# Attention statistics on one core: two heads in three stretches of scores, and one head's row sums joined by a transfer

## The chip, the core and the metric

The kernel runs on one core of a Trainium2 chip. The metric is the device time of one execution in microseconds; the profiled execution has a trace beside it. Five engines work side by side, each in the order of its own list of instructions, and wait for one another by semaphores: PE (TensorE, matrix products; PEld is its loading of weights), DVE (VectorE), ACT (ScalarE), POOL (GpSimd) and SP (SyncE, which here only issues transfers).

## The reference

The inputs are x and a context kv, (8, 512, 1024) each, and three 512 x 512 weights with biases. There are 16 heads of 32 channels in each of 8 batches, so 128 heads in all.

```python
q = einsum('oc,bct->bot', Wq, x) + bq        # k and v from kv in the same way
attn = softmax((q * scale) @ k, axis=-1)     # 1024 x 1024 for each head
mean = attn @ v
ex2  = attn @ (v * v)
std  = sqrt(relu(ex2 - mean * mean))
out  = (instance_norm(x, mask) * std + mean) * mask
```

## The kernel before, in words

`project` computes q, k and v for all batches and parks them in HBM (the first 543 us). `attend` then works through 32 groups of 4 heads (128 channels). Groups 0 to 2 are written out, groups 3 to 30 are one loop, group 31 is written out with an end of its own.

A head is 8 tiles of 128 keys by 1024 queries, each tile in two halves. Each head passes through these steps:

- **Max jobs** (`max_job`, two heads ahead): 16 matmuls of q by k into `qk_max`, which has four banks. DVE takes the maximum of each (`take_max`, line 151), and after 16 of them `take_rows` turns the maxima into a row that SP copies into `q_sb` (`load_maxrow`). Job n writes the bank of job n - 4 and so waits for that maximum.
- **Scores** (`scores`, line 1007): 16 matmuls into `score`, three banks; the row of maxima is subtracted in the matmul itself. ACT takes the exponential of each (`exp`, line 1085) into `probs`, which holds two heads.
- **Products** (`products`, line 1019): `probs` times v and v squared, 8 matmuls for 4 tiles, summed in one bank `pv`. ACT copies it out (`take_pv`), SP regroups it by channel (`regroup`).
- **Row sums**: DVE adds tiles 0 to 2 (`add_first`, line 1192, one call for each half of the queries), POOL adds tiles 3 to 7 (`add_last`, four additions) and then both (`total`, line 1366) into `added`. For a whole group, PE joins the 128 partitions with a matmul by ones (`sums`, line 1033) into two banks of `qk_max`.

The rest of a group (inverse of the sums, variance, root, normalised x) is done one to two groups later: `invert` on DVE, `divide`, `variance`, `times_std` and `plus_mean` on POOL, `mean_squared`, `relu`, `normalise`, `root` on ACT, and transfers on SP (`sums_to_queries`, `recip_to_channels`, `store_out`, `load_x`).

The order on each engine is written out by hand. On PE, each head has two phases of 4 tiles: 8 max jobs and 8 scores in turn (a stretch of scores), then the products of the phase before. So PE goes through four stretches and four runs of 8 products for two heads. The table `TILES` holds the phases, and every engine's `body(g)` loops over heads and phases.

Of the kernel before, what the change touches and what calls it, by code (L numbers as in the profile page):

```python
# [26 lines left out]
ALU = mybir.AluOpType  # L27
# [24 lines left out]
class Maxima:  # L52
# [7 lines left out]
    SUM_PAIR = 0  # L60
    HI, LO, MAX, HALVES = 0, 8, 16, 32

    def __init__(self, nc, ctx, T, scratch):
        GH = self.GH
        self.KT = T // P
        self.scratch = scratch
        self.nc = nc

        def sb(name, shape, dt):
            return ctx.enter_context(nc.sbuf_tensor(name, shape, dt))  # L70

        def psum(name, shape):
# [8 lines left out]
        self.maxima = sb("maxima", [P, self.HALVES + 2 * self.KT], F32)  # L81
# [62 lines left out]
    def take_max(self, dve, g, j, n):  # L144

        head = 4 * g + j
        dve.wait_ge(self.max_ready, self.JOBS * head + n + 1)
        if n == 0:
            wait(dve, self.rows_done, head)
        at = self.HALVES + n  # L150
        dve.tensor_reduce(self.maxima[:, at:at + 1], self.qk_max[:, (n // 2 + 1) % 2, n % 2, :], AX_X,  # L151
                          ALU.max).then_inc(self.max_taken, 1)

    def take_rows(self, dve, g, j):
# [3 lines left out]
        halves = self.maxima[:, self.HALVES:self.HALVES + 2 * KT].rearrange("p (n o) -> p n o", o=2)  # L158
# [22 lines left out]
def bank_of(i):  # L181

    return i % TILES_PER_PHASE % 3


def before_in_bank(i):

    at = i - 1
    while bank_of(at % TILES_PER_GROUP) != bank_of(i):
        at -= 1  # L190
    return at
# [558 lines left out]
def attend(nc, x, out, scratch, sum_rows, recip_rows, norm_ab, mx):  # L750
# [13 lines left out]
    with ExitStack() as ctx:  # L764
# [40 lines left out]
        totalled = sem("totalled")  # L805
# [46 lines left out]
        ALONE = 2  # L852
        HEADS = GH * NG
# [16 lines left out]

        def has_head(g, j):

            return not (is_last(g) and j >= GH)
# [4 lines left out]
        def score_at(g, j, i):  # L878

            n = i % TILES_PER_PHASE - 3  # L880
            if is_last(g) and j >= ALONE and 0 <= n < 4:
                return qk_max[:, n // 2, n % 2, :]
            return score[:, bank_of(i), :]

        def pair_of(j):

            return (last5, sum_sb)[j - LATE]

# [4 lines left out]
        def _(sp):  # L893
# [69 lines left out]

            def body(g):
                for j in range(GH):
# [29 lines left out]
        def _(pe):  # L995
            def scores(g, j, kt, half):
                if kt == 0 and half == 0:
                    pe.wait_ge(maxrow_in[j], 64 * (g + 1))
                i = 2 * KT * j + 2 * kt + half
                n = i % TILES_PER_PHASE  # L1000
                if is_last(g) and j >= ALONE:
                    if n == 3:
                        pe.wait_ge(max_taken, JOBS * HEADS)
                    pe.wait_ge(probs_ready, TILES_PER_GROUP * g + (i - 5 if n == 7 else i - n))
                else:
                    wait(pe, probs_ready, TILES_PER_GROUP * g + before_in_bank(i) + 1)
# [3 lines left out]
            def products(g, j, p):  # L1010

                head = 4 * g + j
                pe.wait_ge(probs_ready, 2 * KT * head + 2 * TILES[p][-1] + 2)
                if p == 0:
                    pe.wait_ge(vsq_ready, 2 * (head + 1))
                    wait(pe, pv_taken, head)
                for kt in TILES[p]:
# [3 lines left out]
                mm.then_inc(pv_done, 1)  # L1021

            def sums(f, jobs):

                late = is_last(f)
                pe.wait_ge(totalled, 4 * f + (LATE if late else GH))
                pe.wait_ge(max_taken, jobs)
                for half, cols in enumerate(halves()):
# [3 lines left out]
                    for h in range(GH):  # L1032
                        mm = pe.matmul(qk_max[h * HD:(h + 1) * HD, mx.SUM_PAIR, half, :], ones[:, :],  # L1033
                                       added[:, h, cols], start=True, stop=not late or h < LATE)
                    if late:
                        for h in range(LATE, GH):
                            mm = pe.matmul(qk_max[h * HD:(h + 1) * HD, mx.SUM_PAIR, half, :], ones[:, :],
                                           pair_of(h)[:, cols], start=False, stop=True)
                    mm.then_inc(sums_ready, 1)

            def body(g):
                for j in range(GH):
                    head = 4 * g + j
                    for p in range(PHASES):
# [6 lines left out]
                        if p:  # L1051
                            products(g, j, p - 1)
                        elif j:
                            products(g, j - 1, PHASES - 1)
                        elif exists(g - 1):
                            products(g - 1, GH - 1, PHASES - 1)
# [4 lines left out]
            products(LAST, GH - 1, PHASES - 1)  # L1061
# [3 lines left out]
        def _(act):  # L1065
# [9 lines left out]
            def exp(g, j, kt):  # L1075
                head = 4 * g + j
                if kt == 0:
                    wait(act, pv_done, PHASES * (head - 1))
                    late = head - 1 - (4 * LAST + LATE) if is_last(g) else 0
                    wait(act, totalled, head - 1 - max(late, 0))  # L1080
                    wait(act, late_total, 2 * late)
# [12 lines left out]
            def take_sums(f):  # L1094
                wait(act, sums_stored, 16 * f)
                for half, cols in enumerate(halves()):
                    act.wait_ge(sums_ready, 2 * f + half + 1)
                    act.activation(sum_sb[:, cols], qk_max[:, mx.SUM_PAIR, half, :], ACT.Copy
# [43 lines left out]

            def body(g):
                for j in range(GH):
# [38 lines left out]
        def _(dve):  # L1183
            def add_first(g, j, half):
# [4 lines left out]
                late = head - 1 - (4 * LAST + LATE) if is_last(g) else 0  # L1189
                if half == 0:  # L1190
                    wait(dve, totalled, head - 1 - max(late, 0))
# [97 lines left out]

            def body(g):  # L1290
                for j in range(GH):
# [52 lines left out]
        def _(pool):  # L1344
            def add_last(g, j, n):


                head, kt = 4 * g + j, n + 4
                pool.wait_ge(probs_ready, 2 * KT * head + 2 * kt + 2)
                if n == 0:  # L1350
                    wait(pool, totalled, head)
                    pool.tensor_tensor(last5[:, :], probs[:, j % 2, 3, :], probs[:, j % 2, 4, :], ALU.add  # L1352
                                       ).then_inc(last_added, 1)
                else:
                    pool.wait_ge(last_added, 4 * head + n)
                    pool.tensor_tensor(last5[:, :], last5[:, :], probs[:, j % 2, kt, :], ALU.add  # L1356
                                       ).then_inc(last_added, 1)

            def total(g, j):
# [3 lines left out]
                pool.wait_ge(first_added, 2 * head + 2)  # L1363
                if j == 0:
                    wait(pool, sums_ready, 2 * g)
                pool.tensor_tensor(added[:, j, :], last5[:, :], first3[:, j % 2, :], ALU.add).then_inc(totalled, 1)  # L1366

            def add_pair(j):

                pool.wait_ge(totalled, 4 * LAST + LATE)  # L1370
# [26 lines left out]

            def body(g):
                for j in range(GH):
# [71 lines left out]
```

## Time and profile before

| | us |
|---|---|
| median of 3 runs (2547.1 to 2548.02) | 2547.97 |
| the profiled execution | 2546.23 |
| its span in the trace | 2544.4 |
| PE busy | 2519.1 |
| DVE busy | 2115.1 |
| POOL busy | 1874.9 |
| ACT busy | 1635.3 |

The span runs from the first instruction of the trace to the last. Busy time is the union of an engine's instructions, without register, branch, semaphore and DMA-issuing instructions. Matmuls overlap one another in the trace, so distances are read from start to start. The granted clock of PE was 0.998 of full speed over the whole span.

### The profile page before, as it was taken

How to read it: one execution, taken by the hardware profiler on the slowest of the kernel's cores; microseconds unless marked ns; L12 is line 12 of the kernel's file. 1: busy time of each engine (PE TensorE's matmuls, PEld its weight loads, DVE VectorE, ACT ScalarE, POOL GpSimd, SP SyncE). 2: the span in 40 equal slices, each digit the busy share in tenths (PEclk: the TensorE clock that was granted, in tenths of full speed). 3: DMA queues.
4: the chain of work that ended last, by engine and by line, in shares of the span. 5: the costliest groups of instructions: out<-in, count | busy, mean ns of one | idle time of the engine just before them, and what ended most of it. 6: DMA issues, size and time to landing. Idle time of an engine off the chain costs nothing.

```text
span 2544.4 us, 46944 instructions
## 1 busy us (share of the span) xinstructions
PE 2519.1 (99%) x11016; PEld 1465.7 (58%) x11016; DVE 2115.1 (83%) x3337; ACT 1635.3 (64%) x2997; POOL 1874.9 (74%) x795
## 2 busy tenths in 40 slices
PE   8999999999999999999999999999999999999997
PEld 7888888865555555555555555555555555555553
DVE  7555555579999999999999999999999999999997
ACT  5333333236777777777777777777777777777776
POOL 1000000027899999999999999999999999999997
PEclk9999999999999999999999999999999999999999
DMA  8666666632334333333334333343333343333332
GB/s 294 235 229 222 228 231 227 219 112 77 98 106 106 101 101 101 106 104 101 101 102 107 106 108 104 102 108 101 101 101 101 105 106 105 103 103 103 103 104 80
DMA packets 221086, 327.68 MB, mean 129 GB/s; under 512 B 88892, under 2 KB 141116, under 8 KB 221048
## 3 DMA queue, kind: packets, MB, share of 16 engines
q1 hardware_dynamic: 221048, 327.23, 43.6%
q8 instruction: 18, 0.29, 0.0%
q14 instruction: 20, 0.16, 0.0%
HBM read 190.55 MB, written 101.94 MB: 115 GB/s over the span
## 4 chain that ended last, share of the span: by engine, by line
PE 76%; DVE 1%; POOL 1%; issue 0%; ACT 0%; POOLq 0%; DVEq 0%; ACTq 0%
PE pv L1019 35%; PE qk_max L141 20%; PE score L1007 18%; PE qk_max L1033 2%; DVE maxima L151 0%; POOL last L1356 0%; POOL mean_ L1381 0%; POOL last L1352 0%; DVE probs L1257 0%; POOL added L1366 0%; POOL x_sb L1392 0%; ACT probs L1085 0%; DVE first L1192 0%; POOL x_sb L1396 0%; DVE probs L1239 0%
## 5 line engine op out<-in xcount | busy, mean ns | idle before, releaser
L151 DVE TENSOR_REDUCE maxima<-qk_max 128x1 f32<-128x512 f32 x2048 | 1249.1, 682 | 147.8 <-PE qk_max L141 137.5
L1085 ACT ACTIVATE probs<-score 128x512 f32<-128x512 f32 x2032 | 1022.9, 623 | 236.6 <-PE score L1007 229.6
L1019 PE MATMUL pv<-probs,vv_sb 128*64 128x512 f32 x4096 | 935.1, 598 | 0.0
L1356 POOL TENSOR_TENSOR last<-last,probs 128x1024 f32<-128x1024 f32 x378 | 901.3, 2384 | 32.4
L141 PE MATMUL qk_max<-k_sb,q_sb 97*128 97x512 f32 x2048 | 835.6, 409 | 1.9 <-PEq L212 1.2
L1007 PE MATMUL score<-q_sb,k_sb 99*128 99x512 f32 x2032 | 806.6, 398 | 0.8 <-ACT probs L1085 0.8
L1352 POOL TENSOR_TENSOR last<-probs 128x1024 f32<-128x1024 f32 x126 | 299.6, 2378 | 594.4 <-ACT probs L1085 594.4
L1019 PEld LDWEIGHTS pv<-probs,vv_sb 128*64 128x64 f32 x4096 | 271.3, 136 | 526.1 <-issue 480.3
L141 PEld LDWEIGHTS qk_max<-k_sb,q_sb 97*128 97x128 f32 x2048 | 387.9, 189 | 282.2 <-issue 204.5
L1192 DVE TENSOR_REDUCE first<-probs 128x512 f32<-128x1536 f32 x256 | 484.8, 1895 | 3.7 <-ACT probs L1085 3.7
L1007 PEld LDWEIGHTS score<-q_sb,k_sb 99*128 99x128 f32 x2032 | 385.6, 190 | 107.6 <-ACT probs L1085 33.8
L1366 POOL TENSOR_TENSOR added<-last,first 128x1024 f32<-128x1024 f32 x126 | 299.9, 2380 | 22.0 <-POOL last L1356 20.9
L471 ACT ACTIVATE out_hi<-proj,bqk 128x512 fp32r<-128x512 f32 x128 | 88.0, 689 | 249.2 <-PE proj L699 221.0
L1092 ACT ACTIVATE pv_sb<-pv 128x512 f32<-128x512 f32 x128 | 76.7, 599 | 251.1 <-PE pv L1019 251.1
L582 DVE SCALAR_TENSOR_TENSOR out_lo<-proj,bqk,out_hi 128x512 fp32r<-128x512 f32 x128 | 95.9, 750 | 145.8 <-ACT out_hi L471 145.7
L699 PE MATMUL proj<-in_hi,w_hi 128*128 128x512 f32 x512 | 200.9, 392 | 6.9 <-DVE in_lo L529 6.1
L699 PE MATMUL proj<-in_hi,w_lo 128*128 128x512 f32 x512 | 200.3, 391 | 0.0
L699 PE MATMUL proj<-in_lo,w_hi 128*128 128x512 f32 x512 | 200.2, 391 | 0.0
L699 PEld LDWEIGHTS proj<-in_hi,w_hi 128*128 128x128 f32 x512 | 96.8, 189 | 28.2 <-issue 7.1
L590 DVE TENSOR_TENSOR v_sb<-proj,bv_sb 128x512 f32<-128x512 f32 x64 | 44.3, 692 | 82.4 <-PE proj L699 70.1
L699 PEld LDWEIGHTS proj<-in_hi,w_lo 128*128 128x128 f32 x512 | 96.7, 189 | 20.6
L699 PEld LDWEIGHTS proj<-in_lo,w_hi 128*128 128x128 f32 x512 | 96.8, 189 | 20.0
(97 smaller groups left out, 1732.6 us busy)
## 6 DMA issues: line engine op xcount, KB each, us to landing
q_sb<-q_hi SPq DMA_DIRECT2D x256, 128.0 KB
k_sb<-k_hi SPq DMA_DIRECT2D x256, 128.0 KB
q_hi<-out_hi SPq DMA_DIRECT2D x32, 512.0 KB, 2.7
q_lo<-out_lo SPq DMA_DIRECT2D x32, 512.0 KB, 4.0
k_hi<-out_hi SPq DMA_DIRECT2D x32, 512.0 KB, 2.7
k_lo<-out_lo SPq DMA_DIRECT2D x32, 512.0 KB, 3.5
v_rows<-v_sb SPq DMA_DIRECT2D x64, 256.0 KB, 3.3
k_sb<-k_lo SPq DMA_DIRECT2D x128, 128.0 KB
```

The lines of the kernel that those rows point to most:

```text
L141: pe.matmul(self.qk_max[:, (t + 1) % 2, half, :], self.q_sb[0:self.MAX_ROW, s, t * P:(t + 1) * P], self.k_sb[0:self.MAX_ROW, s, cols], sta ...
L151: dve.tensor_reduce(self.maxima[:, at:at + 1], self.qk_max[:, (n // 2 + 1) % 2, n % 2, :], AX_X, ALU.max).then_inc(self.max_taken, 1)
L471: act.activation(out_hi[:, o % 2, half * HALF:(half + 1) * HALF], ps[t % BANKS][:, :], ACT.Identity, bias=bqk[:, n, o:o + 1]).then_inc(out ...
L582: dve.scalar_tensor_tensor(out_lo[:, o % 2, cols], ps[t % BANKS][:, :], bqk[:, n, o:o + 1], out_hi[:, o % 2, cols].bitcast(F32), ALU.add, ...
L699: mm = pe.matmul(ps[t % BANKS][:, :], lhsT, rhs, start=(n == 0), stop=(n == len(pairs) - 1))
L1007: pe.matmul(score_at(g, j, i), k_sb[0:ROWS, j, kt * P:(kt + 1) * P], q_sb[0:ROWS, j, halves()[half]], start=True, stop=True).then_inc(scor ...
L1019: mm = pe.matmul(pv[64 * half:64 * half + 64, :], vv_sb[:, j, kt, :], probs[:, j % 2, kt, cols], start=(kt == 0), stop=(kt == KT - 1))
L1085: act.activation(probs[:, j % 2, kt, cols], score_at(g, j, i), ACT.Exp, scale=SCALE).then_inc(probs_ready, 1)
L1192: dve.tensor_reduce(first3[:, j % 2, cols], probs[:, j % 2, 0:3, cols].rearrange("p k q -> p q k"), AX_X, ALU.add).then_inc(first_added, 1)
L1352: pool.tensor_tensor(last5[:, :], probs[:, j % 2, 3, :], probs[:, j % 2, 4, :], ALU.add).then_inc(last_added, 1)
L1356: pool.tensor_tensor(last5[:, :], last5[:, :], probs[:, j % 2, kt, :], ALU.add).then_inc(last_added, 1)
L1366: pool.tensor_tensor(added[:, j, :], last5[:, :], first3[:, j % 2, :], ALU.add).then_inc(totalled, 1)
```

## The change

Groups 1 to 30 get bodies of their own on every engine (`body_by_fives`); groups 0 and 31 keep the old ones. Two heads are one sequence of 16 tiles, cut into stretches of 5, 6 and 5 tiles (`BURSTS`). Behind each stretch stands one run of products (`STRETCHES`: which head, from which tile to which): 4 tiles, 8 tiles, 4 tiles. Three things go with it:

- A stretch can span two heads, so the maxima of two heads have separate places (`maxima` gets 32 columns for them instead of 16, and `take_max` waits for the rows of the head before last).
- The join of sums uses the other pair of banks of `qk_max` (`sums_pair`), and stands behind the second stretch.
- Head 2 of each group (`BY_DMA`), in all groups but the last: POOL adds its tiles 3 to 7 straight into `added`, and a transfer issued by POOL adds DVE's part onto it. Each head has its own semaphore `totalled`.

The orders of `relu`, `normalise`, `root`, `take_pv`, `square_v` on ACT, of `take_rows`, `add_first`, `invert` on DVE and of the transfers on SP are new; the instructions are the same ones.

```diff
+BURSTS = ((0, 5), (5, 11), (11, 16), (16, 21), (21, 27), (27, 32))
+STRETCHES = ((-1, 4, 8), (0, 0, 8), (1, 0, 4), (1, 4, 8), (2, 0, 8), (3, 0, 4))
...
+        def by_fives(g):
+            return not isinstance(g, int) or 0 < g < LAST
+        def sums_pair(f):
+            return 1 if by_fives(f) and by_fives(f + 1) or f == 0 else 0
...
@@ SP
+            def body_by_fives(g):
+                if not exists(g - 2):
+                    sp.wait_ge(mx.v_stored, B * (C // P) * 32)
+                mx.load_maxrow(sp, g, 1)
+                load_head(g, 3)
+                regroup(g - 1)
+                load_head(g, 4)
+                mx.load_maxrow(sp, g, 2)
+                sums_to_queries(g - 1)
+                mx.load_maxrow(sp, g, 3)
+                load_head(g, 5)
+                recip_to_channels(g - 1)
+                load_head(g, 6)
+                if exists(g - 2):
+                    store_out(g - 2)
+                load_x(g - 1)
+                mx.load_maxrow(sp, g, 4)
...
@@ PE
+            def body_by_fives(g):
+                for n, (first, end) in enumerate(BURSTS):
+                    for i in range(2 * first, 2 * end):
+                        j, at = i // JOBS, i % JOBS
+                        if j == 1 and at == 8:
+                            pe.wait_ge(sums_taken, 2 * g)
+                        mx.max_job(pe, g, j + 2, at)
+                        scores(g, j, at // 2, at % 2)
+                    j, first, end = STRETCHES[n]
+                    products(g if j >= 0 else g - 1, j % GH, range(first, end))
+                    if n == 1:
+                        sums(g - 1, JOBS * (4 * g + 2) + 2 * BURSTS[1][1])
...
@@ ACT, behind the exps of stretch n
+                    if n == 0:
+                        if exists(g - 2):
+                            mean_squared(g - 2)
+                        square_v(g, 1)
+                        take_pv(g - 1, GH - 1)
+                    if n == 1:
+                        if exists(g - 2):
+                            relu(g - 2)
+                            normalise(g - 2)
+                            root(g - 2)
+                        take_pv(g, 0)
+                        take_sums(g - 1)
...
@@ DVE
+            def body_by_fives(g):
+                for n, (first, end) in enumerate(BURSTS):
+                    for i in range(2 * first, 2 * end):
+                        mx.take_max(dve, g, i // JOBS + 2, i % JOBS)
+                    if n % 3:
+                        mx.take_rows(dve, g, 2 * (n // 3) + n % 3 + 1)
+                    if n % 3 < 2:
+                        add_first(g, 2 * (n // 3), n % 3)
+                    if n % 3 > 0:
+                        add_first(g, 2 * (n // 3) + 1, n % 3 - 1)
+                    if n == 3:
+                        invert(g - 1)
+                    if n == 4:
+                        take_ab(g - 1)
...
@@ POOL, total
+                if j == BY_DMA:
+                    pool.dma_start(added[:, j, :], first3[:, j % 2, :], accum_op=ALU.add).then_inc(totalled[j], 16)
+                    return
```

On PE, around the join of sums in group 2 (`pv` are the products, `qk_max<-added,ones` the join), the order before has:

```order
L1007 MATMUL score<-q_sb,k_sb 128x512
L1019 MATMUL pv<-probs,vv_sb 64x512 x8
L1033 MATMUL qk_max<-added,ones 32x512 x8
L141 MATMUL qk_max<-k_sb,q_sb 128x512
L1007 MATMUL score<-q_sb,k_sb 128x512
```

and now, at the same join:

```order
L1054 MATMUL score<-q_sb,k_sb 128x512
L1066 MATMUL pv<-probs,vv_sb 64x512 x16
L1081 MATMUL qk_max<-added,ones 32x512 x8
L140 MATMUL qk_max<-k_sb,q_sb 128x512
L1054 MATMUL score<-q_sb,k_sb 128x512
```

The run of products ahead of the join is twice as long; it holds a whole head.

On DVE, from the first stretch of a group on (`maxima<-qk_max` are the maxima, `first<-probs` is `add_first`, lines 159 to 172 are `take_rows`), the order before has:

```order
L151 TENSOR_REDUCE maxima<-qk_max 128x1 x8
L1192 TENSOR_REDUCE first<-probs 128x512
L151 TENSOR_REDUCE maxima<-qk_max 128x1 x8
L159 TENSOR_REDUCE maxima<-maxima 128x8
L160 TENSOR_REDUCE maxima<-maxima 128x8
L165 TENSOR_REDUCE maxima<-maxima 128x8
L172 STREAM_TRANSPOSE turned<-maxima 128x32
L1192 TENSOR_REDUCE first<-probs 128x512
```

and now, through the first three stretches of a group:

```order
L150 TENSOR_REDUCE maxima<-qk_max 128x1 x10
L1282 TENSOR_REDUCE first<-probs 128x512
L150 TENSOR_REDUCE maxima<-qk_max 128x1 x12
L159 TENSOR_REDUCE maxima<-maxima 128x8
L160 TENSOR_REDUCE maxima<-maxima 128x8
L165 TENSOR_REDUCE maxima<-maxima 128x8
L172 STREAM_TRANSPOSE turned<-maxima 128x32
L1282 TENSOR_REDUCE first<-probs 128x512 x2
L150 TENSOR_REDUCE maxima<-qk_max 128x1 x10
L159 TENSOR_REDUCE maxima<-maxima 128x8
L160 TENSOR_REDUCE maxima<-maxima 128x8
L165 TENSOR_REDUCE maxima<-maxima 128x8
```

Runs of 8, 8, 8, 8 maxima became runs of 10, 12, 10; the rows of a head are made behind the second and the third, and two `add_first` stand behind the second.

On POOL, around head 2's total (`last` is POOL's own sum, `first` is DVE's part), the order before has:

```order
L1352 TENSOR_TENSOR last<-probs 128x1024
L1356 TENSOR_TENSOR last<-last,probs 128x1024 x3
L1366 TENSOR_TENSOR added<-last,first 128x1024
L1381 TENSOR_TENSOR mean_<-mean_raw,recip 128x1024
L1382 TENSOR_TENSOR sq<-sq_raw,recip 128x1024
```

and now:

```order
L1463 TENSOR_TENSOR added<-probs 128x1024
L1467 TENSOR_TENSOR added<-added,probs 128x1024 x3
L1475 DMA added<-first 128x1024
L1495 TENSOR_TENSOR mean_<-mean_raw,recip 128x1024
L1496 TENSOR_TENSOR sq<-sq_raw,recip 128x1024
```

The fifth addition is a transfer, and the four ahead of it write `added`.

## Rows read from the trace of the kernel before

**Rows 1.** The page's head: span, and PE's busy time, share, instructions.
```profile
span 2544.4 us, 46944 instructions
...
PE 2519.1 (99%) x11016; PEld 1465.7 (58%) x11016; DVE 2115.1 (83%) x3337; ACT 1635.3 (64%) x2997; POOL 1874.9 (74%) x795
```

**Rows 2.** Windows: busy time (and instructions) of each engine, 30 groups.
```profile
617.19:2482.06 1864.87, 1864.87 (x8163) 967.38 (x8161) 1701.34 (x2761) 1342.18 (x2546) 1770.20 (x747) 1.00 0.39 103
```

**Rows 3.** Timeline of PE: start, length; one stretch, its products, the next stretch.
```profile
1519.46 0.50 PE L141 MATMUL qk_max<-k_sb,q_sb 97*128 97x512 f32 x1
1519.81 0.39 PE L1007 MATMUL score<-q_sb,k_sb 99*128 99x512 f32 x1
...
1523.08 0.39 PE L1007 MATMUL score<-q_sb,k_sb 99*128 99x512 f32 x1
1523.40 3.65 PE L1019 MATMUL pv<-probs,vv_sb 128*64 128x512 f32 x16
1526.98 0.50 PE L141 MATMUL qk_max<-k_sb,q_sb 97*128 97x512 f32 x1
```

**Rows 4.** Timeline of PE at the end: 16 products (32 records), last join.
```profile
2519.28 7.09 PE L1019 MATMUL pv<-probs,vv_sb 128*64 128x512 f32 x32
2526.30 1.48 PE L1033 MATMUL qk_max<-added,ones 128*32 128x512 f32 x10
```

**Rows 5.** Timeline of PE: start of another stretch, and its products.
```profile
1504.28 0.50 PE L141 MATMUL qk_max<-k_sb,q_sb 97*128 97x512 f32 x1
...
1508.36 3.65 PE L1019 MATMUL pv<-probs,vv_sb 128*64 128x512 f32 x16
```

**Rows 6.** Timeline of ACT: the exps of the two stretches.
```profile
1505.35 4.00 ACT L1085 ACTIVATE probs<-score 128x512 f32<-128x512 f32 x8
...
1520.24 4.03 ACT L1085 ACTIVATE probs<-score 128x512 f32<-128x512 f32 x8 [3.50 <-PE score L1007]
```

**Rows 7.** Timeline of DVE: maxima, `add_first`, and (L1222) what follows `invert`.
```profile
1497.30 4.88 DVE L151 TENSOR_REDUCE maxima<-qk_max 128x1 f32<-128x512 f32 x8 [0.82 <-PE qk_max L141]
...
1502.83 1.88 DVE L1192 TENSOR_REDUCE first<-probs 128x512 f32<-128x1536 f32 x1
...
1509.61 1.91 DVE L1192 TENSOR_REDUCE first<-probs 128x512 f32<-128x1536 f32 x1
...
1512.10 0.28 DVE L1222 COPY ab<-norm_ab 128x1 f32 x2
...
1527.53 4.87 DVE L151 TENSOR_REDUCE maxima<-qk_max 128x1 f32<-128x512 f32 x8 [0.82 <-PE qk_max L141]
...
1533.15 1.88 DVE L1192 TENSOR_REDUCE first<-probs 128x512 f32<-128x1536 f32 x1
```

**Rows 8.** Timeline of all engines in group 0, one stretch.
```profile
557.77 3.66 DVE L151 TENSOR_REDUCE maxima<-qk_max 128x1 f32<-128x512 f32 x6
...
558.49 0.19 PEld L141 LDWEIGHTS qk_max<-k_sb,q_sb 97*128 97x128 f32 x1 [1.16 <-DVE maxima L151]
558.49 0.50 PE L141 MATMUL qk_max<-k_sb,q_sb 97*128 97x512 f32 x1 [0.73 <-DVE maxima L151]
...
560.28 0.51 PE L141 MATMUL qk_max<-k_sb,q_sb 97*128 97x512 f32 x1
...
560.96 0.65 PE L1019 MATMUL pv<-probs,vv_sb 128*64 128x512 f32 x2
```

**Rows 9.** Table of waits, whole run: us in total, times, longest.
```profile
PEld qk_max L141 <- DVE maxima L151: 2.1, 4, 1.2
```

**Rows 10.** Transfers by line: count, KB each, median us to landing.
```profile
out<-x_sb SPq DMA_DIRECT2D x31, 512.0 KB, 3.0
...
v_sb<-wv_t SPq DMA_DIRECT2D x1, 1024.0 KB, 8.5
```

**Rows 11.** Timeline of SP: store of the reciprocals, load of x.
```profile
1512.20 0.43 SPq L926 DMA_DIRECT2D recip_rows<-recip_m  x1
...
1527.99 0.34 SPq L937 DMA_DIRECT2D x_sb<-x  x1
```

More of the change, by code:

```diff
@@ L59 @@
     JOBS = 16
-    SUM_PAIR = 0
     HI, LO, MAX, HALVES = 0, 8, 16, 32
@@ L804, in attend @@
         last_added = sem("last_added")
-        totalled = sem("totalled")
+        totalled = [sem(f"totalled{i}") for i in range(GH)]
         regrouped = [sem(f"regrouped{i}") for i in range(GH)]
@@ L1020, in products @@
                                        probs[:, j % 2, kt, cols], start=(kt == 0), stop=(kt == KT - 1))
-                mm.then_inc(pv_done, 1)
+                mm.then_inc(pv_done, PHASES * len(tiles) // KT)
             def sums(f, jobs):
                 late = is_last(f)
-                pe.wait_ge(totalled, 4 * f + (LATE if late else GH))
+                for j in range(LATE if late else GH):
+                    wait_total(pe, f, j)
                 pe.wait_ge(max_taken, jobs)
@@ L1032, in sums @@
                     for h in range(GH):
-                        mm = pe.matmul(qk_max[h * HD:(h + 1) * HD, mx.SUM_PAIR, half, :], ones[:, :],
+                        mm = pe.matmul(qk_max[h * HD:(h + 1) * HD, sums_pair(f), half, :], ones[:, :],
                                        added[:, h, cols], start=True, stop=not late or h < LATE)
@@ L1078, in exp @@
                     wait(act, pv_done, PHASES * (head - 1))
-                    late = head - 1 - (4 * LAST + LATE) if is_last(g) else 0
-                    wait(act, totalled, head - 1 - max(late, 0))
-                    wait(act, late_total, 2 * late)
+                    wait_total(act, g, j - 2)
                 for half, cols in enumerate(halves()):
@@ L1141, in _ @@
             act.activation(table[:, :], ones[:, 0:1], ACT.Exp).then_inc(table_back, 1)
+            def body_by_fives(g):
+                for n, (first, end) in enumerate(BURSTS):
+                    for tile in range(first, end):
+                        exp(g, tile // KT, tile % KT)
+                    if n == 0:
[10 more added lines that the diff above has]
+                        take_sums(g - 1)
+                    if n == 2:
+                        square_v(g, 2)
+                    if n == 3:
+                        square_v(g, 3)
+                        take_pv(g, 1)
+                    if n == 4:
+                        take_pv(g, 2)
+                    if n == 5:
+                        square_v(g, 4)
             def body(g):
+                if by_fives(g):
+                    body_by_fives(g)
+                    return
                 for j in range(GH):
@@ L1188, in add_first @@
                 dve.wait_ge(probs_ready, 2 * KT * head + 2 * 3)
-                late = head - 1 - (4 * LAST + LATE) if is_last(g) else 0
                 if half == 0:
-                    wait(dve, totalled, head - 1 - max(late, 0))
+                    wait_total(dve, g, j - 2)
                 dve.tensor_reduce(first3[:, j % 2, cols], probs[:, j % 2, 0:3, cols].rearrange("p k q -> p q k"),
@@ L1396, in plus_mean, with body_by_fives @@
                 pool.tensor_tensor(x_sb, x_sb, mean, ALU.add).then_inc(out_done, 2)
+            def body_by_fives(g):
+                for n in range(2, 4):
+                    add_last(g - 1, GH - 1, n)
+                total(g - 1, GH - 1)
+                if exists(g - 2):
+                    variance(g - 2)
+                for j in range(GH - 1):
+                    for n in range(4):
+                        add_last(g, j, n)
+                    if j == 0 and exists(g - 2):
+                        times_std(g - 2)
+                        plus_mean(g - 2)
+                    total(g, j)
+                divide(g - 1)
+                for n in range(2):
+                    add_last(g, GH - 1, n)
             def body(g):
+                if by_fives(g):
+                    body_by_fives(g)
+                    return
                 for j in range(GH):
```

81 lines of the change are left out of this document (55 added, 26 removed).

## The prediction, made before the changed kernel ran

> **What bounds the kernel now.** I read the page first. TensorE (PE) is busy for 2519.1 of the span's 2544.4 us [rows 1], so only what shortens PE's own sequence, or makes PE wait, counts. The windows view from the first join of sums (617.19) to the last (2482.06) spans 30 groups: 1864.87 / 30 = 62.16 us a group, PE without a gap, GpSimd (POOL) at 1770 us, 95%, VectorE (DVE) at 1701 us, 91%, ScalarE (ACT) at 72% [rows 2]. So the change has to be judged inside a group, on PE's row.
>
> PE's timeline shows what a group is made of. A stretch of 4 tiles (8 max jobs and 8 scores in turn) goes from 1519.46 to 1523.40, 3.94 us. Scores start every (1523.08 - 1519.81) / 7 = 0.467 us, so 3.94 - 8 x 0.467 = 0.20 us of it are the switch. The 8 products behind it take 1526.98 - 1523.40 = 3.58 us [rows 3]. Two runs of products with nothing between stand once, at the end: 2526.30 - 2519.28 = 7.02 us instead of 7.16 [rows 4]. One stretch in each group is longer: 1508.36 - 1504.28 = 4.08 us [rows 5]. There ACT, coming from the Sqrt and two table loads, starts its first exp at 1505.35, 1.07 us after the stretch's start, where 0.78 is normal (1520.24 - 1519.46) [rows 3, 6].
>
> DVE comes next. Its first maximum starts 0.54 us after the stretch (1527.53 against 1526.98), and the 8 follow at 0.598 us: (4.87 - 0.68) / 7 [rows 3, 7]. DVE is thus slower than PE inside a stretch (0.598 against 0.467), catches up during the products, and PE may be four jobs ahead, since `qk_max` holds four. With 8 jobs that never binds: the table of waits has DVE holding up PE's max jobs four times in the whole run, 2.1 us [rows 9]. Those four are one stretch near 555 us, and they show how such a wait looks. The fourth of the maxima that begin at 557.77 ends at 557.77 + 3 x 0.598 + 0.68 = 560.24, the held job starts at 560.28, and the products at 560.96. The hold sits on the weight load (558.49 for both), so the score behind cannot load early either. From the end of the maximum to the products: 0.72 to 0.73 us [rows 8].
>
> **The change, part by part.** It works in groups 1 to 30, thus 30 times.
>
> Switches saved. Two heads have three stretches (10, 12, 10 jobs) instead of four of 8. Unheld, a stretch of 10 is 3.94 + 2 x 0.467 = 4.87 us, one of 12 is 5.81. So 4 x 3.94 = 15.76 becomes 2 x 4.87 + 5.81 = 15.55: 0.20 us less. Two runs of products become one: 0.14 us less. Per group that is twice 0.34, 0.69 us, and 30 x 0.69 = 20.7 us.
>
> The stall at ACT's Sqrt. `root` moves behind the first stretch of 12, ahead of `take_pv` and `take_sums`. There 7.02 us of products and the join follow, and ACT needs about 6 (Relu, normalise, Sqrt, two table loads), so the exps are no longer late. Saved: 4.08 - 3.94 = 0.14 us a group, 4.2 us [rows 5]. Together the gain is 24.9 us.
>
> PE held by DVE. Job n waits for maximum n - 4. In a stretch of N jobs the products can start no sooner than 0.54 + (N - 5) x 0.598 + 0.68 + 0.73 us after its start. For N = 8 that is 3.74, under 3.94, as seen. For N = 10 it is 4.94 against 4.87, 0.07 lost; for N = 12 it is 6.14 against 5.81, 0.33 lost. A group has four of the first and two of the second: 0.94 us.
>
> DVE late for a stretch. In the third stretch of two heads DVE has 10 maxima, a `take_rows` and one `add_first`. From the last maximum's start to the `add_first` is 1.43 us for the next group's heads (1533.15 - 1527.53 - 4.19) and 1.34 for the own (1502.83 - 1497.30 - 4.19); the `add_first` lasts 1.88 us, 1.80 to where the next may start [rows 7]. So 9 x 0.598 + 1.43 + 1.80 = 8.61 us, against PE's 4.94 + 3.58 = 8.52: 0.10 us late once a group, at the next group's first stretch, which is held already. The own heads' 8.52 are just on time. The fourth stretch with its `invert` takes 5.98 + 2.49 (1509.61 to 1512.10) = 8.47 us [rows 7]; those with 12 jobs have two `add_first` but 13.16 us for them. Held in all: 0.94 + 0.10 = 1.04 us, and 30 x 1.04 = 31.2 us.
>
> GpSimd and the transfer. One of 25 additions a group goes, 2.37 us each (1770.20 / 747) [rows 2]. PE does not wait for it now, so I take nothing for it. What issuing the accumulating transfer costs POOL no row shows; between 0 and 2.37 us it is hidden, as POOL idles 2.9 us a group. Its landing lies between 3.0 us, a 512 KB transfer, and 8.5, the slowest of any size [rows 10]. From the last `add_first` of head 2 (0.54 + 12 x 0.598 + 1.43 + 1.83 = 11.0 us after the fifth stretch's start) to the next group's first exp (6.14 + 7.02 + 8.52 + 0.78 = 22.5) are 11.5 us: hidden at either end, and gain or loss beyond these 0. The Trainium skill, "DMA: Bandwidth & Descriptors", section "Anatomy of one DMA — SWDGE (gpsimd) path", fits 2.0 us plus bytes over 436 GB/s, thus an estimated 3.2 us here. By that the sum is the same.
>
> SyncE. Next group's maxima row now goes out last, behind the reciprocals, a head's load, the store and the load of x. From the reciprocals' store to the load of x it is now 1527.99 - 1512.20 = 15.8 us, of which 2.9 are the maxima row that moves [rows 11]. So it is issued by 9.0 (invert done in the fourth stretch) + 12.9 + 3.0 = 24.9 us, and is wanted by `take_rows` at 28.8. A landing of 3.0 us fits [rows 10]. No cost; each 0.1 us beyond would cost 3 us.
>
> **Sum.** -24.9 + 31.2 = +6.3 us on the profiled execution's 2546.2 (span 2544.4 and 1.8 around it), 2552.5. The median of the runs lies 1.7 above that: 2554.2.
>
> **The rivals.**
> Weights are not held (faster). If only the held job's matmul waits and the weights behind are in place, the held stretch ends 0.11 us earlier: jobs normally stand 0.23 apart, held ones 0.34. Then 12 jobs lose 0.22, 10 lose nothing, and DVE's lateness adds about 0.1: 0.54 against 0.83 gained, -0.29 x 30 = -8.7, 2539. Against it: the weight load itself starts with the release [rows 8]. The Trainium skill, "TensorE: Matmul & The Clock Gate", section "Step-by-step: what each phase is for", says that PE pulls LDWEIGHTS ahead of matmuls in flight, which would be this case. The trace disagrees for a load that carries the wait. Chance 0.12.
> No pacing at all (faster). If four banks are enough lead, all 24.9 us stay: 2523. For it: PE practically never waits for DVE today [rows 9]. Against it: that is with 8 jobs, and the formula that gives the no-hold there gives the hold at 12. Chance 0.08.
> A dearer change of head (slower). The stretch of 12 spans two heads, so a maximum inside it has one more wait to pass, as does a score. If DVE's overlap of 0.08 us (0.68 against 0.598) is lost there and 0.03 more, the maximum that releases the last job is later by 0.11 us, twice a group: +6.6, 2561. It decides only if a DVE wait that is already satisfied breaks the overlap; in the rows such waits stand between stretches, where one cannot tell. Chance 0.17.
> The total or the maxima row comes late (slower). Beyond 11.5 us of landing each us costs 30 us; 2 us late is 2614. Chance 0.05.
>
> **How the numbers follow.** My forecast, PE paced by DVE in the long stretches at about the price of the switches, has 0.58: 2554, its own range 2546 to 2560, as 0.03 us in one stretch kind is 2 to 4 us. About 0.2% (5 us) is what can be told from no change. Faster needs under 2543: the first two rivals and 0.04 of the forecast's low tail, 0.24. Same, to 2553: 0.28 of the forecast and some of the first and third, 0.31. Slower: 0.45. The range 2535 to 2566 leaves out the second and fourth rival and a few hundredths of tails.
>
> **What would show it.** PE's stretches of 12 should last about 6.1 us and those of 10 about 4.9, the table of waits should have DVE holding max jobs in every group, the run of 16 products 7.0 us, and no stretch be late for ACT. A group should be 62.4 us. Stretches of 5.8 us with no wait for DVE would prove me wrong; so would exps that wait for head 2's total.

## The result, and the profile after

| | before | after |
|---|---|---|
| median, us (15 runs each) | 2547.19 (2546.05 to 2549.21) | 2553.6 (2552.44 to 2554.97) |
| profiled execution, us | 2546.23 | 2552.87 |
| span, us | 2544.4 | 2551.1 |

The changed kernel takes 1.0024 times as long, 95% interval 1.0017 to 1.0031: 6.4 us more between the medians, where the prediction's sum was 6.3. The time of 2554.0 was right to 0.4 us.

The page's head says little more than [rows 1] did. PE is still busy for 99% of the span, and the same 11016 matmuls take 6.1 us more of it, so PE's new waits lie inside its busy time and this view cannot show them. POOL has 44 us less to do, and the time did not fall.

```profile
span 2551.1 us, 47057 instructions
...
PE 2525.2 (99%) x11016; PEld 1456.9 (57%) x11016; DVE 2095.6 (82%) x3337; ACT 1637.1 (64%) x2997; POOL 1830.5 (72%) x795
```

What happened is on PE's timeline (start, length, engine, line, what), here the fourth, fifth and sixth stretch of a group and the first of the next. Each stretch is two lines: its first max job and the products behind it.

```profile
1508.16 0.50 PE L140 MATMUL qk_max<-k_sb,q_sb 97*128 97x512 f32 x1
...
1513.10 3.65 PE L1066 MATMUL pv<-probs,vv_sb 128*64 128x512 f32 x16
1516.69 0.50 PE L140 MATMUL qk_max<-k_sb,q_sb 97*128 97x512 f32 x1
...
1522.16 0.50 PE L140 MATMUL qk_max<-k_sb,q_sb 97*128 97x512 f32 x1
1522.50 0.40 PE L1054 MATMUL score<-q_sb,k_sb 99*128 99x512 f32 x1
1522.83 7.09 PE L1066 MATMUL pv<-probs,vv_sb 128*64 128x512 f32 x32
1529.85 0.50 PE L140 MATMUL qk_max<-k_sb,q_sb 97*128 97x512 f32 x1
...
1534.78 3.65 PE L1066 MATMUL pv<-probs,vv_sb 128*64 128x512 f32 x16
1538.36 0.50 PE L140 MATMUL qk_max<-k_sb,q_sb 97*128 97x512 f32 x1
...
1543.40 1.08 PE L1066 MATMUL pv<-probs,vv_sb 128*64 128x512 f32 x4
```

The stretches last 4.94, 6.14, 4.93 and 5.04 us. Two runs of products in one take 1529.85 - 1522.83 = 7.02 us, the same as at the end of before [rows 4]. The last stretch is the one that the prediction has late.

The same long stretch on DVE and on the weight loads of PE (PEld; the bracket is the idle time before and what ended it):

```profile
1517.23 7.27 DVE L150 TENSOR_REDUCE maxima<-qk_max 128x1 f32<-128x512 f32 x12
...
1522.16 0.19 PEld L140 LDWEIGHTS qk_max<-k_sb,q_sb 97*128 97x128 f32 x1 [0.30 <-DVE maxima L150]
```

Twelve maxima from 1517.23 in 7.27 us are one of 0.68 and eleven of 0.599: no slower in a stretch that spans two heads. The eighth ends at 1517.23 + 7 x 0.599 + 0.68 = 1522.10, the last max job starts at 1522.16, and the products at 1522.83, 0.73 after that maximum's end, as in [rows 8].

The table of waits (us in all, times, longest) has what [rows 9] had four times now 328 times: those four, eight in each of groups 1 and 2, and eleven in each group of the loop (3 to 30):

```profile
PEld qk_max L140 <- DVE maxima L150: 84.0, 328, 1.1
...
PEld score L1054 <- ACT probs L1147: 5.1, 16, 0.7
```

The 84.0 us are idle time of the weight loader, whose loads otherwise start 0.2 us ahead of their matmuls. What PE lost is less, about 30 us (e1, below). A sum in this table is not the loss.

The other terms, on ACT (with the start of PE's stretch) and on POOL with its transfer (the gaps between the lines are other work and idle time):

```profile
1491.37 1.05 ACT L1177 ACTIVATE sq<-sq 128x1024 f32<-128x1024 f32 x1
...
1497.23 0.20 ACT L1183 ACTIVATE table<-ones 128x1 f32<-128x1 f32 x1
...
1500.41 5.01 ACT L1147 ACTIVATE probs<-score 128x512 f32<-128x512 f32 x10
```

```profile
1499.64 0.50 PE L140 MATMUL qk_max<-k_sb,q_sb 97*128 97x512 f32 x1
```

```profile
1527.46 0.89 POOL L1475 DMA_DIRECT2D added<-first  x1 [1.44 <-DVE first L1282]
1528.07 2.67 POOL L1495 TENSOR_TENSOR mean_<-mean_raw,recip 128x1024 f32<-128x1024 f32 x1
1530.40 2.69 POOL L1496 TENSOR_TENSOR sq<-sq_raw,recip 128x1024 f32<-128x1024 f32 x1
1532.77 2.67 POOL L1463 TENSOR_TENSOR last<-probs 128x1024 f32<-128x1024 f32 x1
1535.52 7.31 POOL L1467 TENSOR_TENSOR last<-last,probs 128x1024 f32<-128x1024 f32 x3
```

```profile
added<-first POOLq DMA_DIRECT2D x31, 512.0 KB, 5.4
```

ACT's Relu, normalise, Sqrt and table loads take 1497.43 - 1491.37 = 6.06 us beside the long products, and the next exps start at 1500.41, 0.77 after their stretch (1499.64), which is the normal distance. The accumulating transfer is issued at 1527.46 and lands 5.4 us later, at 1532.9; the exps that follow it in the next group start at 1539.14.

### The profile page after: what moved, and what is told of

It reads as the page before. It is cut to its first block, busy times and chain, and to the rows that moved or that the text cites. A ratio compares the mean times of both kernels' runs of the same rounds, so it can differ in the third digit from the quotient of the medians.

```text
span 2551.1 us, 47057 instructions
## 1 busy us (share of the span) xinstructions
PE 2525.2 (99%) x11016; PEld 1456.9 (57%) x11016; DVE 2095.6 (82%) x3337; ACT 1637.1 (64%) x2997; POOL 1830.5 (72%) x795
## 4 chain that ended last, share of the span: by engine, by line
PE 76%; DVE 1%; POOL 1%; issue 0%; ACT 0%; POOLq 0%; DVEq 0%; ACTq 0%
PE pv L1066 35%; PE qk_max L140 21%; PE score L1054 18%; PE qk_max L1081 2%; DVE maxima L150 0%; POOL last L1467 0%; DVE first L1282 0%; POOL mean_ L1495 0%; DVE probs L1347 0%; POOL last L1463 0%; POOL added L1479 0%; POOL x_sb L1506 0%; ACT probs L1147 0%; POOL x_sb L1510 0%; DVE probs L1329 0%
## 5 line engine op out<-in xcount | busy, mean ns | idle before, releaser
L1066 PE MATMUL pv<-probs,vv_sb 128*64 128x512 f32 x4096 | 921.9, 597 | 0.0
L140 PE MATMUL qk_max<-k_sb,q_sb 97*128 97x512 f32 x2048 | 854.8, 419 | 1.9 <-PEq L219 1.2
L1467 POOL TENSOR_TENSOR last<-last,probs 128x1024 f32<-128x1024 f32 x285 | 679.5, 2384 | 25.8 <-ACT probs L1147 1.6
L1463 POOL TENSOR_TENSOR last<-probs 128x1024 f32<-128x1024 f32 x95 | 235.5, 2479 | 558.2 <-ACT probs L1147 555.6
L1066 PEld LDWEIGHTS pv<-probs,vv_sb 128*64 128x64 f32 x4096 | 276.5, 137 | 544.1 <-issue 515.5
L1282 DVE TENSOR_REDUCE first<-probs 128x512 f32<-128x1536 f32 x256 | 479.3, 1893 | 3.7 <-ACT probs L1147 3.7
L1479 POOL TENSOR_TENSOR added<-last,first 128x1024 f32<-128x1024 f32 x95 | 226.2, 2381 | 19.2 <-POOL last L1467 12.7
L1467 POOL TENSOR_TENSOR added<-added,probs 128x1024 f32<-128x1024 f32 x93 | 221.5, 2382 | 24.2 <-ACT probs L1147 18.8
```

The costliest lines, as they stand in the source:

```text
L140: pe.matmul(self.qk_max[:, (t + 1) % 2, half, :], self.q_sb[0:self.MAX_ROW, s, t * P:(t + 1) * P], self.k_sb[0:self.MAX_ROW, s, cols], sta ...
L1066: mm = pe.matmul(pv[64 * half:64 * half + 64, :], vv_sb[:, j, kt, :], probs[:, j % 2, kt, cols], start=(kt == 0), stop=(kt == KT - 1))
L1282: dve.tensor_reduce(first3[:, j % 2, cols], probs[:, j % 2, 0:3, cols].rearrange("p k q -> p q k"), AX_X, ALU.add).then_inc(first_added, 1)
L1463: pool.tensor_tensor(to, probs[:, j % 2, 3, :], probs[:, j % 2, 4, :], ALU.add).then_inc(last_added, 1)
L1467: pool.tensor_tensor(to, to, probs[:, j % 2, kt, :], ALU.add).then_inc(last_added, 1)
```

## The experiments

The theory was the prediction's: the change saves PE about 25 us in switches and ACT's stall, and DVE, four jobs behind at most, takes 31 back in the longer stretches and at the start of a group. Rivals were that the transfer or the new order of POOL and SP costs the time, that the saving itself is smaller, and that the lateness at a group's start has another cause.

The median carries up to 3 us that have nothing to do with the loop: group 1 began between 601.5 and 604.8 us in the traces of the variants (602.1 before, 603.3 after). The sharper measure is the mean over groups 4 to 29 of one profiled execution. In us, from the start of a stretch to its products, and for the first stretch also to its first maximum:

| kernel | group | stretches 1 to 6 | first maximum |
|---|---|---|---|
| before | 62.17 | eight of 3.94 (one of these 4.08) | 0.54 |
| after | 62.35 | 5.04, 6.14, 4.93, 4.94, 6.14, 4.94 | 0.64 |
| e1 | 61.36 | 4.88, 5.83, 4.87, 4.88, 5.80, 4.87 | 0.64 |
| e2 | 62.16 | eight of 3.94 (one of these 4.08) | 0.54 |
| e3 | 62.17 | eight of 3.94 (one of these 4.08) | 0.64 |
| e4 | 62.34 | 5.03, 6.14, 4.94, 4.94, 6.14, 4.94 | 0.64 |
| e5 | 62.07 | 5.03, 6.00, 4.94, 4.94, 6.00, 4.94 | 0.64 |
| e6 | 62.33 | 5.03, 6.13, 4.93, 4.94, 6.13, 4.94 | 0.63 |
| e7 | 62.08 | 5.03, 6.01, 4.94, 4.94, 6.01, 4.94 | 0.63 |
| e8 | 62.03 | eight of 3.94 (one of these 3.95) | 0.54 |
| e9 | 62.24 | 4.94, 6.13, 4.94, 4.94, 6.13, 4.93 | 0.54 |
| e10 | 62.35 | 5.04, 6.14, 4.94, 4.94, 6.14, 4.93 | 0.64 |
| e11 | 62.03 | 4.95, 6.01, 4.94, 4.94, 6.01, 4.94 | 0.54 |
| e12 | 63.03 | 3.93, 8.52, 3.94, 3.94, 8.53, 3.94 | 0.63 |

**DVE's pace taken away (e1, e2).** Each maximum reads half of its columns, in after and in before.

```diff
-  dve.tensor_reduce(self.maxima[:, at:at + 1], self.qk_max[:, (n // 2 + 1) % 2, n % 2, :], AX_X,
+  dve.tensor_reduce(self.maxima[:, at:at + 1], self.qk_max[:, (n // 2 + 1) % 2, n % 2, 0:256], AX_X,
```

> The changed kernel, but each maximum is taken over the first 256 of the 512 columns only (the other half is left out of the maxima). Theory (VectorE paces the long stretches): a maximum then takes about half of 0.598 us, no max job is held, the stretches are 4.87 and 5.81 us, a group 62.36 - 1.04 = 61.3 us, and the kernel 2553.6 - 30 = about 2523 us. Rival (something else in the new order costs the time: the transfer, GpSimd, the change of head inside a stretch): stays above 2540 us.

> The kernel before with the same halved maxima (control of e1_after_half_max; half of the columns is left out of the maxima). Theory: in the old order VectorE holds nothing up, so the time stays at 2547 us within 2 us, and the change alone is worth the difference to e1_after_half_max, -24 us. Rival (VectorE also slows the old order, unseen): 2535 us or less.

After with it: 2522.07 us, 0.9902 of before (0.9885 to 0.9918), 25.0 us under it. Before with it: 2546.23, 0.9997 (0.9987 to 1.0006), and the group is the same to 0.01 us. In the table of waits of e1 the line of `qk_max` for DVE is gone. A long stretch of e1, first DVE, then PE:

```profile
1440.82 5.57 DVE L150 TENSOR_REDUCE maxima<-qk_max 128x1 f32<-128x256 f32 x12 [1.33 <-PE qk_max L140]
```

```profile
1440.28 0.50 PE L140 MATMUL qk_max<-k_sb,q_sb 97*128 97x512 f32 x1
...
1446.08 1.51 PE L1066 MATMUL pv<-probs,vv_sb 128*64 128x512 f32 x6
```

The stretch is 5.80 us, PE's own length, and DVE goes at PE's rate. So the whole gain of 25 us (forecast 24.9) is in the new order, and DVE's rate alone takes it away; before, that rate cost nothing.

**The transfer and the order apart (e3, e4).** e3 keeps the old order with the transfer, e4 the new order with the addition on POOL.

```diff
@@ e3
-            return not isinstance(g, int) or 0 < g < LAST
+            return False
-            return 1 if by_fives(f) and by_fives(f + 1) or f == 0 else 0
+            return 0
@@ e4
-        BY_DMA = 2
+        BY_DMA = 9
```

> The changed kernel with the old order in all groups, so of the change only the accumulating transfer for head 2, the two places for the maxima and the semaphores stand. Theory: the transfer is hidden, 2547 us within 2 us of the kernel before. Rival (the transfer or its issue costs, 0.2 us a group): 2553 us; (a freer GpSimd gains): below 2543 us.

> The changed kernel with GpSimd's fifth addition for head 2 instead of the transfer: the three stretches alone. Theory: GpSimd has room for the 2.38 us in a group of 62.4, so 2553.6 us within 2 us. Rival (GpSimd is the limit in the new order and the transfer is what carries it): above 2560 us. Rival (the transfer is what costs): 2547 us.

e3: 2547.52 us, 1.0002 (0.9993 to 1.0012). e4: 2552.3 us, 1.0021 (1.0011 to 1.0031). The transfer is worth nothing in either order; the loss is the order's. POOL itself gains by it. Head 2's addition in e4 and the fourth instruction behind it:

```profile
1526.61 2.36 POOL L1479 TENSOR_TENSOR added<-last,first 128x1024 f32<-128x1024 f32 x1 [1.02 <-DVE first L1282]
...
1536.08 2.37 POOL L1467 TENSOR_TENSOR last<-last,probs 128x1024 f32<-128x1024 f32 x1
```

These are 9.47 us apart. In after, from the issue of the transfer to the same place, it is 1535.52 - 1527.46 = 8.06. The 1.4 us become idle time of POOL, which PE does not wait for.

**The held job's place (e5).** In the stretches of 6 tiles the last pair is turned round: first the score, which waits for nothing, then the held max job.

```diff
-                        mx.max_job(pe, g, j + 2, at)
-                        scores(g, j, at // 2, at % 2)
+                        if end - first == 6 and i == 2 * end - 1:
+                            scores(g, j, at // 2, at % 2)
+                            mx.max_job(pe, g, j + 2, at)
+                        else:
+                            mx.max_job(pe, g, j + 2, at)
+                            scores(g, j, at // 2, at % 2)
```

> The changed kernel, but at the end of each stretch of 12 the last score stands ahead of the last max job. Theory (the hold on the last max job's weight load also holds the score behind it): with the max job last, only the products stand behind the hold, and the next limit is ScalarE: the last score's bank is free 0.78 + 8 x 0.477 + 0.65 = 5.25 us after the stretch's start, the max job follows 0.39 behind and the products 0.33 behind that, so the stretch is 5.98 us instead of 6.14, and the kernel 2553.6 - 60 x 0.16 = 2544 us. Rival (maxima alone set the end, the order does not matter): 2553.6 us. Rival (ScalarE does not bind): 5.81 us, 2534 us.

2544.77 us, 0.999 of before (0.9981 to 0.9999): the only version with the full work whose interval lies below 1, if barely. The end of a long stretch on PE, which began at 1450.95:

```profile
1450.95 0.50 PE L140 MATMUL qk_max<-k_sb,q_sb 97*128 97x512 f32 x1
...
1456.15 0.63 PE L1054 MATMUL score<-q_sb,k_sb 99*128 99x512 f32 x2
1456.62 0.39 PE L140 MATMUL qk_max<-k_sb,q_sb 97*128 97x512 f32 x1
1456.94 1.51 PE L1066 MATMUL pv<-probs,vv_sb 128*64 128x512 f32 x6
```

In after 0.67 us pass from the last max job, which is held, to the products (1522.16 to 1522.83), here 0.32, since no score stands between. The stretch is 0.135 us shorter, 60 times 8.1 us; the group says (62.35 - 62.07) x 30 = 8.4. So a job behind the held one pays too. What ends the stretch now is ACT, as the expectation has it. The waits in e5:

```profile
PEld qk_max L140 <- DVE maxima L150: 65.3, 268, 1.0
PEld score L1054 <- ACT probs L1151: 15.4, 76, 0.7
```

Against after, 60 waits of max jobs for DVE are gone and 60 of scores for ACT are new, one in each long stretch. The 0.135 us are thus what there was to gain before ACT's limit.

**ACT's stall at the root (e8).** Before, with a copy for the Sqrt and without the table loads.

```diff
-                act.activation(std, sq[:, :], ACT.Sqrt).then_inc(std_done, 1)
-                if not (isinstance(f, int) and f == LAST - 1):
-                    act.activation(table[:, :], ones[:, 0:1], ACT.Exp).then_inc(table_back, 1)
+                at_end = isinstance(f, int) and f == LAST - 1
+                act.activation(std, sq[:, :], ACT.Sqrt if at_end else ACT.Copy).then_inc(std_done, 1)
```

> The kernel before with a plain copy in place of the Sqrt in groups before the last (so without its two table loads; the root is left out of those groups). Theory: ScalarE is no longer late to the stretch behind it, 0.14 us in each of 30 groups, 2547.1 - 4.2 = 2543 us. Rival (the longer stretch has another cause): 2547 us.

2543.97 us, 0.9987 (0.9978 to 0.9997), some 3.3 us under before. All stretches are 3.94 or 3.95, and the group is 62.17 - 62.03 = 0.14 us shorter, 4.2 over 30, as forecast. The wait of scores for ACT in before, then in e8:

```profile
PEld score L1007 <- ACT probs L1085: 33.8, 161, 0.7
```

```profile
PEld score L1007 <- ACT probs L1085: 5.1, 16, 1.1
```

The 145 waits that go are ACT's lateness behind the root. The 16 that stay are there in after too: the new order has removed the same waits.

**DVE's lateness at a group's start (e6, e7, e9 to e11).** e6 moves one `add_first` out of DVE's way, from the sixth stretch to the next group's first; e7 is e6 with the swap of e5.

```diff
+                    if n == 0 and by_fives(g - 1):
+                        add_first(g - 1, GH - 1, 1)
+                    if n == 1:
+                        add_first(g, 0, 0)
-                    if n % 3 < 2:
+                    if 0 < n % 3 < 2 or n == 3:
                         add_first(g, 2 * (n // 3), n % 3)
-                    if n % 3 > 0:
+                    if n % 3 > 0 and n != 5:
                         add_first(g, 2 * (n // 3) + 1, n % 3 - 1)
...
+                        if is_last(g) and (j, p) == (0, 0):
+                            add_first(g - 1, GH - 1, 1)
```

> The changed kernel, but the last add_first of a group moves from the sixth stretch to the next group's first, and that group's first add_first to its second stretch. Theory (VectorE comes 0.10 us late to each group's first stretch): that stretch is 4.94 us instead of 5.04, and the kernel 2553.6 - 30 x 0.10 = 2550.5 us. Rival (that stretch is late for another reason): 2553.6 us. Rival (head 3's total, now 4 us later on GpSimd, holds up the exponentials): above 2556 us.

> The changed kernel with the edits of e5_last_pair_swapped and e6_late_sum_moved together. Theory: the two savings add up, 2553.6 - 9.6 - 3.1 = 2541 us, under the kernel before by 6 us. Rival (one limit takes the place of the other): 2544 us or more.

Both missed. e6: 2553.39 us, 1.0025 (1.0015 to 1.0035), no gain; e7: 2545.5, 0.9993 (0.9984 to 1.0002), no better than e5. The first maximum of a group in e6 and the stretch's start on PE:

```profile
1413.37 6.07 DVE L150 TENSOR_REDUCE maxima<-qk_max 128x1 f32<-128x512 f32 x10 [1.73 <-PE qk_max L140]
```

```profile
1412.74 0.50 PE L140 MATMUL qk_max<-k_sb,q_sb 97*128 97x512 f32 x1
...
1417.78 2.80 PE L1066 MATMUL pv<-probs,vv_sb 128*64 128x512 f32 x12
```

DVE idles for 1.73 us and still starts 0.63 after the stretch, not 0.54; the products come after 5.04. So something else, of the same size, lay under DVE's lateness. The order of DVE's instructions at this place, in after (first two) and with the two waits of `take_max` exchanged (last two):

```
L41 REGISTER_ALU [waits max_ready]
L150 TENSOR_REDUCE maxima<-qk_max 128x1 [waits rows_done]

L148 ISA [waits rows_done]
L150 TENSOR_REDUCE maxima<-qk_max 128x1 [waits max_ready]
```

In before the wait for `rows_done` is an instruction of its own ahead of the maximum, which itself waits for PE's job. In after the value of `rows_done` (the head before last) is worked out in a register, in the first head of a group alone, by an instruction that stands behind the wait for PE's job. Where the first stretch is not held, that costs nothing: e1 and e3 have the maximum at 0.64 too. e9 is e6 with the waits exchanged, e10 is after with them exchanged, e11 is e9 with the swap.

```diff
-        dve.wait_ge(self.max_ready, self.JOBS * head + n + 1)
         if n == 0:
             wait(dve, self.rows_done, head - 1)
+        dve.wait_ge(self.max_ready, self.JOBS * head + n + 1)
```

> e6_late_sum_moved with the two waits of a head's first maximum in the other order: first for rows_done, long met, then for max_ready. In e6_late_sum_moved VectorE sat idle 1.7 us before each group's first maximum and still began it 0.63 us after the stretch's start, not 0.54. Theory (two causes lie over each other: VectorE's work, 0.10 us too long, and the value of the rows_done wait, computed only after max_ready is met): with both gone that stretch is 4.94 us, and the kernel 2553.5 - 3 = 2550.5 us. Rival (a third cause, such as the loop's jump): 2553.5 us.

> The changed kernel with only the waits in the other order. Theory: VectorE's own work still brings it 0.10 us late to each group's first stretch, so 5.04 us there and 2553.6 us. Rival (the order of the waits is all of it): 2550.5 us.

> e7_both with the waits in the other order: last score ahead of the last max job in stretches of 12, the late add_first moved, the waits in the other order. Theory: the first stretch 4.94, the long ones 6.00 us, so 2544.8 - 3 = 2542 us, below the kernel before by 5 us. Rival (a third cause of the late first stretch): 2545 us.

e9: the first maximum comes at 0.54 and the first stretch takes 4.94.

```profile
1414.59 6.07 DVE L150 TENSOR_REDUCE maxima<-qk_max 128x1 f32<-128x512 f32 x10 [1.62 <-PE qk_max L140]
```

```profile
1414.05 0.50 PE L140 MATMUL qk_max<-k_sb,q_sb 97*128 97x512 f32 x1
...
1418.99 1.51 PE L1066 MATMUL pv<-probs,vv_sb 128*64 128x512 f32 x6
```

Its group is 0.11 us shorter, 3.2 us over 30, and its time 2551.71 us, 1.0019 (1.001 to 1.0028), beside e10's 2553.27, 1.0025 (1.0015 to 1.0035) with a first stretch of 5.04. Either edit alone gives nothing and both give 0.10 us: two causes that overlap, each enough. The medians alone would not show 3 us; the stretches do. e11 has the short first stretch (4.95) and the swapped long ones (6.01), but its time, 2545.09 us, 0.9992 (0.9983 to 1.0001), is not below e5's. By the groups it gains 0.04 x 30 = 1.3 us on e5, and its group 1 began 0.6 us later: whether it is the better of the two is open.

Groups 1 and 2 show where both come from. They are written out, so the values of their waits are constants. In after, group 2 begins at 665.58, its first maximum comes at 0.54 and its first stretch takes 4.94: nothing is late. DVE ahead of it, and (from 1530.39) at the same place in the loop:

```profile
657.60 6.07 DVE L150 TENSOR_REDUCE maxima<-qk_max 128x1 f32<-128x512 f32 x10 [1.54 <-PE qk_max L140]
...
663.98 0.17 DVE L165 TENSOR_REDUCE maxima<-maxima 128x8 fp32r<-128x16 f32 x1
664.18 0.21 DVE L172 STREAM_TRANSPOSE turned<-maxima 128x32 f32<-128x32 f32 x1
...
666.12 6.07 DVE L150 TENSOR_REDUCE maxima<-qk_max 128x1 f32<-128x512 f32 x10
```

```profile
1530.39 6.07 DVE L150 TENSOR_REDUCE maxima<-qk_max 128x1 f32<-128x512 f32 x10 [1.53 <-PE qk_max L140]
...
1536.78 0.17 DVE L165 TENSOR_REDUCE maxima<-maxima 128x8 fp32r<-128x16 f32 x1
1537.08 0.21 DVE L172 STREAM_TRANSPOSE turned<-maxima 128x32 f32<-128x32 f32 x1
...
1539.01 6.06 DVE L150 TENSOR_REDUCE maxima<-qk_max 128x1 f32<-128x512 f32 x10
```

From first maximum to first maximum it is 8.52 us in group 1, PE's own time, and 8.62 in the loop. The difference sits in `take_rows`: the transposition starts 0.03 us after the reduction ahead of it ends in group 1, and 0.13 in the loop. There too a wait value (for the row of the head before) is worked out in a register by an instruction that carries the wait for that reduction. So the first cause, DVE's work, is of the same kind as the second; no run changes this wait alone. Group 3, the first of the loop, comes behind a written-out group, so it has the second cause alone: its first maximum comes at 0.64 in after and at 0.54 in e10, its first stretch takes 5.05 and 4.94. In groups 1 and 2 of e9 and e10 the exchange does harm: there the wait for PE's job becomes the instruction of its own, and the first and the fourth stretch take 5.01 to 5.02.

**The formula at another length (e12).** Stretches of 4, 8 and 4 tiles, with the sums in the first pair of banks.

```diff
-BURSTS = ((0, 5), (5, 11), (11, 16), (16, 21), (21, 27), (27, 32))
+BURSTS = ((0, 4), (4, 12), (12, 16), (16, 20), (20, 28), (28, 32))
-            return 1 if by_fives(f) and by_fives(f + 1) or f == 0 else 0
+            return 0
-                        if j == 1 and at == 8:
+                        if j == 1 and at == 10:
```

> The changed kernel with stretches of 4, 8 and 4 tiles (8, 16, 8 jobs) in place of 5, 6 and 5; the join of sums uses the first pair of banks again. Just as many switches are saved. Theory (the formula 0.54 + (N - 5) x 0.598 + 0.68 + 0.73 us for a held stretch): 16 jobs take 8.53 us, unheld they would take 7.68; 8 jobs take 3.94, and where VectorE's 8 maxima, rows and add_first (7.9 to 8.0 us against PE's 7.52) bring it 0.4 to 0.5 us late, 4.14 (fourth stretch) and 4.24 (first). Per group 33.3 us of stretches instead of 32.1, so 2553.6 + 30 x 1.2 = 2590 us. Rival (PE is held for a fixed time, whatever the length): 2554 us. Rival (no hold by VectorE): below 2530 us.

2573.29 us, 1.0105 (1.0088 to 1.0122). A long stretch on PE:

```profile
1429.39 0.50 PE L140 MATMUL qk_max<-k_sb,q_sb 97*128 97x512 f32 x1
...
1437.25 0.50 PE L140 MATMUL qk_max<-k_sb,q_sb 97*128 97x512 f32 x1
...
1437.91 1.51 PE L1066 MATMUL pv<-probs,vv_sb 128*64 128x512 f32 x6
```

8.52 us, where 0.54 + 11 x 0.598 + 0.68 + 0.73 gives 8.53 and PE unheld needs 3.94 + 8 x 0.467 = 7.68. The time missed the expected 2590, because that sum also had DVE late for the short stretches, with one maximum counted twice; the table shows them at 3.94. Without it: 2 x 0.85 lost and 0.83 gained in a group, 0.87 x 30 = 26 on 2546.8, so 2573.

## Why the prediction was right

**Switches and ACT's stall, 24.9 us.** Measured 25.0 (e1 against before). The group of e1 is 62.17 - 61.36 = 0.81 us shorter, forecast 0.69 + 0.14. The stall's part is the 0.14 us (e8).

**PE held by DVE, 1.04 us a group.** Measured 62.35 - 61.36 = 0.99. By stretch, after against e1: 0.06 to 0.07 in those of 10 (forecast 0.07), 0.31 and 0.33 in those of 12 (0.33). The formula also gave 16 jobs to 0.01 us.

**DVE late at the next group's first stretch, 0.10 us.** The size was right, 0.10. Of the cause it had one half. DVE takes as long as worked out (1539.01 - 1530.39 = 8.62 us, forecast 8.61), and a maximum starts the moment `add_first` lets it. But 0.10 us of the 1.43 that the sum counts as work is the wait in `take_rows`, as the 8.52 of group 1 show. And the step missed the second cause, the wait of the first maximum whose value is computed behind another wait: had the prediction been asked what moving the `add_first` saves, it would have said 3 us, and the answer was nothing.

**The transfer, POOL and SP, nothing.** Shown by e3 and e4 for the transfer. Its landing of 5.4 us lies inside the bounds of 3.0 and 8.5, with 6 us to spare. The Trainium skill, "DMA: Bandwidth & Descriptors", section "Anatomy of one DMA — SWDGE (gpsimd) path", from which 3.2 us were estimated, is 2.2 us short here. SP's row of maxima came in time: no line of the waits has a score or a `take_rows` waiting for it. That was not tested by a run of its own.

**The rivals.** Weights not held: the stretches of 12 take 6.14 us where this rival has 5.81 + 0.22 = 6.03, and e5 shows that a job behind the held load is late too. No pacing: refuted by the waits in every group. A dearer change of head: 12 maxima in 7.27 us have no dearer one among them. Late total: hidden, as above. The median rose 6.4 us against 30 x (62.35 - 62.17) = 5.4 in the loop; the rest is no more than the start of group 1, which is 1.2 us later in after's trace than in before's. That 6.4 stands so close to 6.3 is thus partly luck; the terms are borne out by the stretches one by one.

## What to carry to other kernels

Merging stretches on the busiest engine saves switches only while the engine that empties its buffers keeps up over the longer stretch: work out the start of the last job from the number of buffers and the two rates before the merge, and expect the hold to grow with each job (0.13 us for each beyond ten here). Put the held instruction last, so that nothing free queues behind it. Let an instruction carry the wait that is met last itself, and put the wait met earlier ahead of it. If an edit that removes a cause changes nothing, look for a second cause of the same size under it before the first is dropped.

## What the runs showed of the hardware

- A wait on a weight load also holds what stands behind it: the held max job starts 0.06 us after its maximum ends, and the score behind it stands 0.34 us later, where unheld jobs stand 0.23 apart. The swap (e5) got 0.135 us back per stretch, and then ACT set its end.
- When the wait that is met last is carried by an instruction ahead of the maximum, the maximum starts later: 0.63 us after the stretch instead of 0.54 where that instruction works out a wait value in a register (e6 against e9), 0.62 where it only waits (e9 and e10, groups 1 and 2). With the wait that was met long before ahead instead, it cost nothing.
- The accumulating transfer saves POOL 1.4 us of the addition's 2.4 (8.06 us instead of 9.47 to the fourth instruction behind). Its issue lasts 0.89 us, and the next addition starts 0.61 after it. The three additions behind it last 2.67 to 2.69 us instead of 2.38, but they overlap: their starts are 2.33 and 2.37 apart, about as in e4 (2.35), and the fourth alone comes late, by 0.3 us (2.75 after the third instead of 2.45).
